# A graph network of four layers: the stretches between its gather passes rebuilt

### Which function is being tuned?

```python
x = layernorm(x + gat(x, L0))        # one attention layer, 4 heads of 64
x = layernorm(x + gin(x, L1))        # sum over neighbours, perceptron, layernorm
x = layernorm(x + gat_gat(x, L2))    # two attention layers, relu between
x = layernorm(x + relational(x, L3)) # 16 relations, weighted sum

def gat(x):                          # per head
    h = x @ W
    alpha = leaky_relu(a_src[src] + a_dst[dst], 0.2)
    w = softmax of alpha over the edges of one dst
    return segment_sum(w * h[src], dst) + bias

def gin(h):
    z = (1.0 + eps) * h + segment_sum(h[src], dst)
    z = relu(z @ W1 + b1) @ W2 + b2
    r = z + h
    ln = (r - mu) * rsqrt(var + 1e-5) * gamma + beta
    return relu(ln)
```

### Which lines change?

- Opening: a table's seven tiles are turned four and three into one PSUM bank each, and ScalarE empties a bank with one ACTIVATE. `pr.prepare` moves ahead of the wait for the block starts. Three of seven bias additions move ahead of the gates, a fourth among them.
- First gap: the first group of seven blocks is cut into two and five; ScalarE empties the product's PSUM in place of VectorE, two blocks behind its copies.
- The plain sum pass after it: the own rows are scaled and biased one group ahead inside the first four batches, which are unrolled (in the last pass too), in place of all seven groups at the start.
- Perceptron: statistics of the first norm follow each block; ScalarE applies both norms block by block between its copies; GpSimd multiplies by gamma and adds beta block by block; three buffers of rows in place of two; the projection follows four ticks behind in place of three.
- Second gap: the first rows are loaded ahead of the weights, and `pr.prepare` comes after the first average.

```diff
 def lay_out_and_project:
-    TURNS = 2
+    PARTS = ((0, 4), (4, CHUNKS))
   tensor, table(a):
-        for c in range(CHUNKS):
-            n = a * CHUNKS + c
-            if n >= TURNS:
-                pe.wait_ge(saved, n - TURNS + 1)
-            nc.tensor.transpose(p_tr[:, n % TURNS, 0:P], arr[:, a, c, :], ...).then_inc(turned, 1)
+        for i, (c0, c1) in enumerate(PARTS):
+            if a:
+                pe.wait_ge(saved, (a - 1) * 2 + i + 1)
+            for c in range(c0, c1):
+                last = nc.tensor.transpose(p_tr[:, i, (c - c0) * P:(c - c0 + 1) * P], ...)
+            last.then_inc(turned, 1)
   scalar, table(a):
-        for c in range(CHUNKS): ...
-            act.activation(OUTS[a][:, c * P:z], p_tr[:, n % TURNS, 0:z - c * P], ACT.Copy)
+        for i, (c0, c1) in enumerate(PARTS):
+            z = min(c1 * P, TILES if a >= 6 else STEPP)
+            act.wait_ge(turned, 2 * a + i + 1)
+            act.activation(OUTS[a][:, c0 * P:z], p_tr[:, i, 0:z - c0 * P], ACT.Copy)
   vector:
+    pr.prepare(dve)                       # ahead of the wait for bdone
     dve.wait_ge(bdone, 1)
...
-    pr.prepare(dve)                       # ahead of the wait for rows_in
...
+    for c in range(3):
+        add_bias(c)
     diagonals(0)
     for c in range(CHUNKS):
+        if c == 4:
+            add_bias(3)
...
-    for c in range(GROUPS):
+    for c in range(4, GROUPS):
+        add_bias(c)
     pr.split(dve)

 class Norm:
+    def stats_one(self, dve, w, b, y):
+        w.inc(dve.bn_stats(self.stats[:, b, :], y(b)))
+    def spread_end(self, dve, w, a, z):   # spread without its bn_stats
...
+    def apply_one(self, act, n, b, y):
+        act.wait_ge(self.coef_ok, n + 1)
+        act.activation(y(b), y(b), ACT.Identity, scale=self.inv[:, b:b + 1],
+                       bias=self.shift[:, b:b + 1]).then_inc(self.applied, 1)

 def aggregate:
   vector, turn(q, i, b), with q an integer:
+        if b1 is not None and isinstance(s, int) and s < BLOCKS:
+            if s % GROUP == GROUP - 3 and s // GROUP + 1 < GROUPS:
+                begin(s // GROUP + 1)
+            if s % GROUP == 0:
+                dve.wait_ge(begun, 2 + s // GROUP)
...
-        for c in range(GROUPS): ...       # scale and bias all seven groups
-        dve.wait_ge(begun, 1 + GROUPS)
-    with dve.Fori(0, LOOPS) as i:
+        begin(0)
+    for q in range(4):
+        turn(q, q // SLOTS, q % SLOTS)
+    with dve.Fori(0, LOOPS - 1) as i:

 def finish_first:
-    cuts = [(c * GROUP, (c + 1) * GROUP) for c in range(GROUPS)]
+    cuts = [(0, 2), (2, GROUP)] + [(c * GROUP, (c + 1) * GROUP) for c in range(1, GROUPS)]
   scalar, copies(c):
         for n in range(*cuts[c]):
             act.wait_ge(turned, n + 1)
-            if n >= TS:
-                act.wait_ge(mult, n - TS + 1)
             act.activation(xT[:, n % TS, :], p_t[:, n % TS, 0:DIM], ACT.Copy).then_inc(copied, 1)
+            if n >= 2:
+                evacuate(n - 2)
+    def evacuate(n):
+        act.wait_ge(mult, n + 1)
+        act.activation(g.sums[:, n, 0:DIM], p_y[:, n % TS, 0:DIM], ACT.Copy).then_inc(evac, 1)
   vector:
-        if c >= 2:
-            evacuate(c - 2)

 def finish_second:
   sync:
+    at.load(sp, 0)
     pr.load_weights(sp)
-    at.load(sp, 0)
   vector:
-    pr.prepare(dve)
     for c, (a, z) in enumerate(cuts):
...
         at.average(dve, w, c).then_inc(averaged, 1)
-        if c:
+        if c == 0:
+            pr.prepare(dve)
+        else:

 def perceptron:
+    NR = 3
+    LAG = 4
-    R = sb.sb("mlp_r", [P, 2, GROUP, DIM], FP32)
+    R = sb.sb("mlp_r", [P, NR, GROUP, DIM], FP32)
+   gpsimd:
+    for n in range(BLOCKS + 1):
+        if n < BLOCKS:
+            pool.wait_ge(ln1.applied, n + 1)
+            pool.tensor_tensor(r(n), r(n), vec[:, 1, :], ALU.mult).then_inc(scaled, 1)
+        if n:
+            pool.wait_ge(scaled, n)
+            pool.tensor_tensor(r(n - 1), r(n - 1), vec[:, 2, :], ALU.add).then_inc(shifted, 1)
   tensor:
-        if t >= 3:
-            pe.wait_ge(ln2.applied, t - 2)
...
+            if there(t - LAG) and k < GROUP:
+                pe.wait_ge(ln2.applied, m + 1)
                 pr.turn(pe, m, g.X[:, m, :])
   scalar, block k of tick t:
-        if k == 3 and one:
-            ln1.apply(act, t - 1, *span(t - 1), r)
+        if k and there(t - 1):
+            ln1.apply_one(act, t - 1, (t - 1) * GROUP + k - 1, r)
+        if k and there(t - 3):
+            ln2.apply_one(act, t - 3, (t - 3) * GROUP + k - 1, x)
...
-    if two:
-        ln2.apply(act, t - 2, *span(t - 2), x)
   vector, block k of tick t:
+        if there(t - 3):                  # ahead of the blocks
+            ln2.factors(dve, w, t - 3, *span(t - 3))
         if there(t):
             evacuate(n)
+            if k:
+                dve.wait_ge(evac, n)
+                ln1.stats_one(dve, w, n - 1, r)
         if k == 0 and there(t - 1):
             ln1.factors(dve, w, t - 1, *span(t - 1))
         if k == 2 and there(t - 2):
             add(t - 2)                    # waits for shifted
         if k == 3 and there(t + 1):
             keep(t + 1)
         if k == 4 and there(t - 2):
             ln2.spread(dve, w, *span(t - 2), x)
-        if k == 5 and one:
-            with_gamma(t - 1)
-        if k == 6 and one:
-            with_beta(t - 1)
-            add(t - 1)
```

More of the change, by code:

```diff
@@ L368, in table @@
                 def table(a):
[L369 to L373, removed]
+                    for i, (c0, c1) in enumerate(PARTS):
+                        z = min(c1 * P, TILES if a >= 6 else STEPP)
+                        act.wait_ge(turned, 2 * a + i + 1)
+                        act.activation(OUTS[a][:, c0 * P:z], p_tr[:, i, 0:z - c0 * P],
                                        ACT.Copy).then_inc(saved, 1)
@@ L498, in _, with add_bias @@
                 dve.wait_ge(const, 10)
+                def add_bias(c):
+                    dve.wait_ge(pr.turned, (c + 1) * GROUP)
+                    dve.tensor_tensor(g.X[:, group_of(c), :], g.X[:, group_of(c), :],
+                                      bias_sb[:, :].unsqueeze(1).to_broadcast([P, GROUP, DIM]),
+                                      ALU.add).then_inc(biased, 1)
+                dve.wait_ge(bias_in, 16)
+                for c in range(3):
+                    add_bias(c)
                 diagonals(0)
@@ L556, in spread @@
             .then_inc(self.var_ok, 1)
+    def stats_one(self, dve, w, b, y):
+        w.inc(dve.bn_stats(self.stats[:, b, :], y(b)))
+    def spread_end(self, dve, w, a, z):
+        w.settle(dve)
+        for b in range(a, z):
+            w.inc(dve.bn_aggr(self.mv[:, b, :], self.stats[:, b, :]))
+        w.settle(dve)
+        dve.tensor_scalar(self.std[:, a:z], self.mv[:, a:z, 1], LN_EPS, None, ALU.add)\
+            .then_inc(self.var_ok, 1)
+    def apply_one(self, act, n, b, y):
+        act.wait_ge(self.coef_ok, n + 1)
+        act.activation(y(b), y(b), ACT.Identity, scale=self.inv[:, b:b + 1],
+                       bias=self.shift[:, b:b + 1]).then_inc(self.applied, 1)
     def root(self, act, n, a, z):
@@ L1281, in _ @@
                             by_act.indices(act, i, BY_ACT[i])
[L1282 to L1284 removed]
+                        if first <= u < first + GO:
+                            by_act.bring(act, i, (u - first) * SHARE, min((u - first + 1) * SHARE, P))
+                        if u == first + GO:
                             room(act, u + 1)
@@ L1325, in make_onehot, with begin @@
                                           ALU.is_equal, ALU.mult).then_inc(onehot_ok, 1)
+                def begin(c):
+                    own = into[:, group_of(c), 0:DIM]
+                    dve.scalar_tensor_tensor(
+                        out=own, in0=own, scalar=one_eps[:, 0:1],
+                        in1=bias[:, :].unsqueeze(1).to_broadcast([P, GROUP, DIM]),
+                        op0=ALU.mult, op1=ALU.add).then_inc(begun, 1)
                 def turn(q, i, b, last=False):
@@ L1347, in _ @@
                     dve.wait_ge(begun, 1)
[L1348 to L1353, removed]
-                    dve.wait_ge(begun, 1 + GROUPS)
-                with dve.Fori(0, LOOPS) as i:
+                    begin(0)
+                for q in range(4):
+                    turn(q, q // SLOTS, q % SLOTS)
+                with dve.Fori(0, LOOPS - 1) as i:
                     for b in range(SLOTS):
-                        turn(i * SLOTS + b, i, b)
-                for b in range(PEELED):
-                    turn(LOOPS * SLOTS + b, LOOPS, b, last=b == PEELED - 1)
+                        turn(i * SLOTS + (4 + b), i, b)
+                for q in range((LOOPS - 1) * SLOTS + 4, BATCHES):
+                    turn(q, q // SLOTS, q % SLOTS, last=q == BATCHES - 1)
 class Attended:
@@ L1448, in finish_first @@
     with Memory(nc) as sb:
-        cuts = [(c * GROUP, (c + 1) * GROUP) for c in range(GROUPS)]
```

(74 more changed lines are left out.)

79 lines of the change are left out of this document (33 added, 46 removed).

### What did one profiled run look like?

One profiled execution on the slowest core, in us unless ns is written; L12 is line 12 of the kernel. 1 busy time (PEld: TensorE's weight loads), 2 busy tenths in 40 slices (PEclk: granted clock), 3 DMA queues, 4 the chain that ended last, 5 costly groups with the idle time before them and its releaser, 6 DMA issues. The chain is left out here.

```text
span 6744.3 us, 115386 instructions
## 1 busy us (share of the span) xinstructions
PE 4684.8 (69%) x15413; PEld 3010.4 (45%) x15413; DVE 4348.5 (64%) x15043; ACT 3136.4 (47%) x12043; POOL 4090.9 (61%) x4303
## 2 busy tenths in 40 slices
PE   5777777555655566777777677777789998555554
PEld 4444444343434344444444444444544444334433
DVE  4888888855555566887877777788871001555555
ACT  3777777510000015888888577787853332000000
POOL 2777777347777732777777277777720002777776
PEclk8777777778787877777777777777789999877787
DMA  5555555333333322544545444554544444333334
GB/s 164 158 164 164 162 163 163 114 92 112 111 111 112 111 62 75 140 140 140 140 140 140 132 137 139 140 142 138 140 150 161 162 152 138 110 112 111 111 111 122
DMA packets 459776, 891.78 MB, mean 132 GB/s; under 512 B 96962, under 2 KB 292494, under 8 KB 459182
## 3 DMA queue, kind: packets, MB, share of 16 engines
q0 software_dynamic: 204336, 574.37, 30.9%
q1 hardware_dynamic: 239233, 300.19, 13.6%
q10 hardware_dynamic: 15628, 11.14, 0.6%
HBM read 710.63 MB, written 168.96 MB: 130 GB/s over the span
## 5 line engine op out<-in xcount | busy, mean ns | idle before, releaser
L867 POOL DMA_INDIRECT sb_a_rows<-gat_rows,sb_src_rows x2623 | 2499.5, 953 | 1217.6 <-issue 1201.9
L984 ACT ACTIVATE sb_a_rows<-sb_a_rows,sb_a_ex 128x65 f32<-128x65 f32 x10548 | 2547.0, 335 | 5.7
L954 PE MATMUL ps_a_psum<-sb_a_rows,sb_a_onehot 128*128 128x268 f32 x5274 | 2011.3, 529 | 408.4 <-DVE sb_a_onehot L996 241.7
L1309 PE MATMUL ps_a_psum<-sb_a_rows,sb_a_onehot 128*128 x3516 | 1175.5, 491 | 883.0 <-ACTq L1294 564.4
L954 PEld LDWEIGHTS ps_a_psum<-sb_a_rows,sb_a_onehot 128*128 128x128 f32 x5274 | 1230.9, 255 | 941.5 <-DVE sb_a_onehot L996 671.5
L1309 PEld LDWEIGHTS ps_a_psum<-sb_a_rows,sb_a_onehot 128*128 128x128 f32 x3516 | 808.9, 243 | 1250.0 <-issue 1118.5
L1253 POOL DMA_INDIRECT sb_a_rows<-relation_rows,sb_tile_rows x810 | 767.9, 948 | 980.6 <-POOLq L2070 733.0
L1015 DVE TENSOR_TENSOR sb_sums<-sb_sums,ps_a_psum 128x268 f32 x2460 | 1053.6, 428 | 36.4 <-PE ps_a_psum L954 22.3
L1253 POOL DMA_INDIRECT sb_a_rows<-node_rows,sb_tile_rows x810 | 773.1, 954 | 309.0 <-issue 278.3
L996 DVE TENSOR_SCALAR sb_a_onehot<-sb_iota_f,sb_place 128x128 f32<-128x128 f32 x2637 | 811.3, 308 | 48.3 <-issue 47.1
L1680 PE MATMUL ps_rel_py<-sb_rel_w,sb_rel_xt 128*128 128x512 f32 x1568 | 683.4, 594 | 0.5 <-ACT sb_rel_xt L1688 0.5
(11 more groups left out here) (207 smaller groups left out, 3412.9 us busy)
## 6 DMA issues: line engine op xcount, KB each, us to landing
relation_rows<-sb_rel_out SPq DMA_DIRECT2D x98, 1024.0 KB, 4.4
sb_a_turned<-edge_to_node SPq DMA_DIRECT2D x118, 480.0 KB
sb_a_rows<-gat_rows,sb_src_rows POOLq DMA_INDIRECT x2623
sb_a_sp_held<-gat_rows SPq DMA_DIRECT2D x1792, 1.0 KB
sb_a_places<-places_in_block SPq DMA_DIRECT2D x59, 480.0 KB
edge_to_node<-sb_a_turned SPq DMA_DIRECT2D x59, 480.0 KB
sb_a_sp_held<-node_rows SPq DMA_DIRECT2D x1664, 1.0 KB
sb_a_sp_held<-relation_rows SPq DMA_DIRECT2D x1664, 1.0 KB
```

Of the source, the lines that this page charges most:

```text
L867: pool.indirect_dma_start(out=G[:, q % SLOTS, k, :], out_offset=None, in_=g.table, in_offset=bass.IndirectOffsetOnAxis(ap=g.rows[:, q * K ...
L954: nc.tensor.matmul(p_sum[:, k % OHS, 0:ROW], onehot[:, k % OHS, :], G[:, b, k, :], start=True, stop=True).then_inc(summed, 1)
L984: last = act.activation(part, part, ACT.Copy, scale=ex[:, b, k * HEADS + h:k * HEADS + h + 1])
L1309: nc.tensor.matmul(p_sum[:, k % OHS, 0:DIM], onehot[:, k % OHS, :], flat(G[:, bass.ds(slot[k], 1), :]), start=True, stop=True).then_inc(su ...
```

### What were the times without the change?

| engine | busy us | share of the span |
|---|---|---|
| TensorE (PE) | 4684.8 | 69% |
| VectorE (DVE) | 4348.5 | 64% |
| GpSimd (POOL) | 4090.9 | 61% |
| ScalarE (ACT) | 3136.4 | 47% |

### What happened to the run time?

Change in run time: -1.1%.

The kernel after the change takes 6679.1 us (median; 6676.6 to 6683.3). The kernel before, measured beside it, takes 6752.2 us (6744.8 to 6764.2). The ratio is 0.9891, 95% interval 0.9874 to 0.9908: 73.1 us less. The profiled execution after took 6683.3 us.

A forecast was written before the change was run, and what follows sets the result against it. Stretches between gather passes of fixed length set the gain: opening 13, first gap 25, perceptron 36 and second gap 1 us sum to 75 us less. Predicted 6677 us, 8 times in 10 between 6645 and 6712.

The forecast's parts named there:

- The first gap: Between gather passes: with ScalarE emptying PSUM and a two-block first group, 11 us a group, 25 us less over the gap.
- The opening: Before the first gather: tables turned into banks halve VectorE's 19.48 us wait, four bias adds move; 13 us less, not 17.
- the bias additions moved into waits: Start of kernel: four of seven bias adds (7.8 us) move into waits, with TensorE's projections and last row store limiting the end.
- The perceptron: Stretch before the second attention pass: ticks of 24.18 us fall to an estimated 17 to 20 us; 36 us less.
- a fourth tail tick: End of the perceptron stretch: one more tail tick, subtracted from the gain over six ticks; no separate size given.
- gamma and beta leave VectorE: Perceptron tick: two operations of 2.02 us each move from VectorE to GpSimd, helping ticks reach 17 to 20 us.
- The second reason: Perceptron tick: statistics by block fill VectorE's waits for TensorE, helping ticks reach 17 to 20 us; no separate size.
- The strongest rival: Perceptron and opening: GpSimd's 98 small operations hold VectorE off SBUF, ticks 30 us or more, about 6775 us; slower given 0.02.
- Passes of unchanged length: Gather passes: assumed to keep their length, so what a stretch between them loses leaves the total.
- 1 us from the second gap: Second gap between gather passes: the change there saves 1 us.

### Why the forecast came out where it did

The main cause: three stretches between the gather passes became shorter, the opening by 18.1 us, the first gap by 24.2 and the perceptron by 32.8 (75.1 us together), and the passes behind them, which start when the stretch ends, kept their length to within 0.8 to 5.9 us. Each was tested by undoing a part: with VectorE emptying PSUM in the gap again, the gap was 20.4 us longer; with the tables turned tile by tile again, the first gather came 13.0 us later; with gamma and beta back on VectorE the perceptron was 15.5 us longer, and with ScalarE's norms applied seven in a row 22.0 us longer. The total, 73.1 us less, lies close to the 75 us forecast, but that is in part luck: two of its three terms were off in opposite directions, and one mechanism of the third gave nothing.

**The first gap (forecast 25 us, measured 24.2): right.** It was said that VectorE, emptying PSUM for TensorE between two averages, made a group last 16 us instead of 10, and that ScalarE could empty instead. The groups came 10.3 to 12 us apart after the change, and 15.9 to 16.8 apart when that part alone was undone. In one such group of 16.75 us TensorE waited 6.4 us for VectorE to empty, and VectorE 5.1 us for TensorE's products. What remains, 24.2 - 20.4 = 3.8 us, is left for the short first group; no run shows that share by itself.

**The opening (forecast 13 us, measured 18.1): too small.** It was said that turning the tables four and three to a bank would save half of VectorE's wait of 19.48 us for the first gate product. The product came 13.2 us earlier (70.28 against 83.45 us), and with the tables alone put back it was at 83.44 again: the transfers by tile, each waiting for ScalarE to empty a slot, had cost 13 us, not 9.7. The step that missed is what was halved: the eight tables together fell from 27.7 to 14.7 us, nearly half, but the forecast halved only VectorE's wait of 19.48 us, which begins when some of them are done, while what all eight save comes off its end. The forecast also held that the bias additions moved into waits would not count in full, as TensorE's projections and the last store would limit the end. That holds: the seven additions took 13.65 us behind the gates, four of them (7.8 us) moved away and the preparation came earlier, and 18.1 - 13.0 = 5.1 us came of it. Before, VectorE's first operation of the next pass (a memset) started 13.3 us behind the issue of the last store of rows; after the change it starts 8.3 us behind it, and it did so too when the tables put back had made both 13 us later. That store is the limit now.

**The perceptron (forecast 36 us, measured 32.8): too large, and one of its reasons fell.** A tick was forecast at 17 to 20 us and lasts 20.5, and a fourth tail tick was counted as a loss. Six ticks of 20 to 17 us would give 25 to 43 us before that loss, so 36 us needed a tick near 17. Both terms were off, and the errors partly cancelled: the six ticks, taken between VectorE's first emptyings of the seven groups' products, gave 25.3 us, and the tail behind them, up to the next pass, became 7.2 us shorter in spite of its fourth tick (68.6 to 61.4). Two reasons were given for the tick. That gamma and beta leave VectorE is true: back on VectorE they made the tick 23.7 us. The windows of one tick show why this is not the full price of two operations of 2.02 us; they are, in order, of the kernel before, of the changed kernel, and of the changed kernel with gamma and beta back on VectorE (columns as in the page: length, busy of PE, PEld, DVE, ACT, POOL, granted clock, DMA share, GB/s):

```profile
2498.02:2522.20 24.18, 17.71 (x79) 14.26 (x78) 17.42 (x47) 13.47 (x40) 0.00 (x0) 0.83 0.00 1
```

```profile
2484.61:2505.05 20.44, 17.28 (x85) 14.70 (x84) 14.13 (x44) 14.29 (x44) 13.31 (x15) 0.92 0.14 48
```

```profile
2493.42:2517.14 23.72, 17.77 (x85) 14.61 (x84) 17.34 (x46) 14.29 (x44) 0.00 (x0) 0.93 0.12 41
```

VectorE loses 3.2 us of work in a tick (17.34 to 14.13) and the tick 3.3. A tick is TensorE's work and its waits: 17.3 us of work and one wait of 3.2 us for ScalarE's copy of the hidden rows at the tick's head, 20.5 us together; with gamma and beta back on VectorE, 17.8 us and waits of 5.9; before the change, 17.7 us and waits of 6.5. So 17 us would have needed a TensorE without waits. In the tick of the changed kernel the waits listed for TensorE, VectorE and ScalarE include

```profile
PE ps_mlp_pz L1882 <- ACT sb_mlp_ht L1909: 3.2, 1, 3.2
```

```profile
DVE sb_mlp_r L1945 <- PE ps_mlp_pz L1882: 5.6, 3, 3.0
```

```profile
ACT sb_mlp_n_std L585 <- DVE sb_mlp_n_std L574: 2.9, 1, 2.9
```

(us in total, times, longest us). VectorE works 14.1 us of the 20.5 and does not fill the tick, but it is still in the chain: ScalarE, for whose copy TensorE waits 3.2 us, has itself waited 2.9 us for the variance with which VectorE ends the tick before. In the tick before the change TensorE's longest idle time ended where ScalarE's seven applications of the second norm did, and these had waited for VectorE:

```profile
2500.51 3.55 ACT L574 ACTIVATE sb_x<-sb_x,sb_mlp_n_shift,sb_mlp_n_inv 128x256 f32<-128x256 f32 x7 [4.15 <-DVE sb_mlp_n_shift L566]
...
2504.16 0.66 PE L1813 MATMUL ps_mlp_pt<-sb_ident,sb_sums 128*128 128x128 f32 x2 [4.82 <-issue]
```

The second reason, that the first norm's statistics done block by block fill VectorE's waits for TensorE, gave nothing: with the statistics done by group again the tick stayed at 20.4 us. They do fill waits, as VectorE waits 5.6 us of a tick for TensorE with them by block and 7.5 us with them by group, but the tick does not follow. Over the whole stretch undoing them cost 3.9 us (188.4 us, against 181.3 to 184.5 in four runs that left this stretch as it is); where these came from is not shown.

What the forecast left out is worth more: ScalarE applying both norms block by block between its copies. With the seven applications in a row again, 3.55 us at a stretch on ScalarE, as this line of that run shows,

```profile
2498.39 3.55 ACT L580 ACTIVATE sb_x<-sb_x,sb_mlp_n_shift,sb_mlp_n_inv 128x256 f32<-128x256 f32 x7
```

ticks lasted 21.8 to 23.1 us, VectorE's addition waited for GpSimd, whose input now came in one lump, and the last such wait in the tail was 6.74 us: 22.0 us in all. Of these, 18.3 us came in the tail, where TensorE's projection waited behind each seven applications and a group took 13.3 to 13.5 us against 8.4 to 8.5; the six ticks took only 3.4 us more. So a tail of four ticks without the order by block is longer (79.6 us) than the tail of the kernel before (68.6). In the longest of those ticks TensorE's busy time was 19.24 us at a mean granted clock of 0.85, against 17.29 at 0.92; how much of the 22 us is the clock and how much the waits was not separated. The single undoings (15.5, 22.0 and 3.9 us) add up to more than the 32.8 us gained, so their shares overlap and cannot be added.

**The strongest rival (GpSimd's small operations hold VectorE off SBUF; ticks of 30 us, 6775 us): real, but small.** In a tick of the changed kernel, GpSimd and then VectorE:

```profile
2504.64 0.73 POOL L1861 TENSOR_TENSOR sb_mlp_r<-sb_mlp_r,sb_mlp_vec 128x256 f32<-128x256 f32 x1 [1.31 <-ACT sb_mlp_r L580]
2505.33 2.51 POOL L1864 TENSOR_TENSOR sb_mlp_r<-sb_mlp_r,sb_mlp_vec 128x256 f32<-128x256 f32 x1
2507.80 0.72 POOL L1861 TENSOR_TENSOR sb_mlp_r<-sb_mlp_r,sb_mlp_vec 128x256 f32<-128x256 f32 x1
2508.49 2.51 POOL L1864 TENSOR_TENSOR sb_mlp_r<-sb_mlp_r,sb_mlp_vec 128x256 f32<-128x256 f32 x1
```

```profile
2507.51 0.41 DVE L566 BATCH_NORM_STATS2 sb_mlp_n_stats<-sb_mlp_r 128x6 f32<-128x256 f32 x1
2507.85 2.56 DVE L1940 TENSOR_TENSOR sb_mlp_r<-sb_x,sb_mlp_vec 128x1792 f32<-128x1792 f32 x1
2510.33 0.41 DVE L1945 TENSOR_TENSOR sb_mlp_r<-sb_mlp_r,ps_mlp_pz 128x256 f32<-128x256 f32 x1
```

VectorE's operation of 2.02 us takes 2.56 us when a small one of GpSimd (2507.80) has begun just ahead of it, and GpSimd's next (2508.49) ends only 0.6 us behind the end of VectorE's. VectorE loses 0.2 to 0.5 us at each such meeting, with operations of 0.7 us; GpSimd loses 1.8 us (2.51 - 0.73), and has the time: it is busy for 13.3 us of the tick. Before, in the first gap, the same engine's scalings of 3.2 us each cost VectorE 2.9 us (4.91 against 2.02). The Trainium skill, SBUF — State Buffer, "Who interferes with whom", says that a VectorE instruction with two SBUF inputs contends with a GpSimd instruction that reads SBUF, and that the one issued first is served whole; the trace agrees, with 0.73 us become 2.51 beside VectorE's product.

**Passes of unchanged length, and 1 us from the second gap.** The second gap gave 0.6 us (84.3 to 83.7), which is no gain that these runs can tell: with the same code it took 82.3 to 88.1 us in seven traces. The passes were taken as fixed, and in time they are, as far as these runs can tell: with the plain sum passes put back as before, the kernel took 6671.1 us, ratio 0.9889 (0.9872 to 0.9905) against 0.9891. The new sum pass took 1020.7 to 1026.1 us in six traces and the old one 1019.7 and 1021.2 in two, so a loss of up to 5 us stays open.

### What carries over to other kernels?

Between two passes with a barrier, look for the engine that is both a consumer and a servant: VectorE emptying PSUM for TensorE between its own steps cost about 6 us in each of the later groups. Where several engines pass blocks along in a tick, order each engine's work by block, and look at the tail as well as at the tick: seven short operations in a row on ScalarE cost more (22 us, 18 of them in the tail) than all that VectorE handed over (15.5 us). Before counting an operation moved "into a wait" as a gain, check that the wait is one that the length of the tick hangs on: VectorE's waits shrank from 7.5 to 5.6 us, and the tick stayed.

### What was not expected of the hardware?

- A 2 us operation of VectorE with two SBUF inputs also holds up GpSimd's issue of a gather: 0.95 us became 1.69 to 2.75 us, at each of the seven operations. The Trainium skill, SBUF — State Buffer, "Who interferes with whom", reports `tensor_tensor` as not stalling such a DMA; the operation here was a `scalar_tensor_tensor`, and for it the measurement decides.
- Seven such operations spread out cost no less in held-up issues than seven back to back (7.4 to 9.9 us against 6.1 and 6.3): each one catches one gather, so spreading them does not avoid the meeting.
- The mean granted clock of TensorE in a tick of the perceptron rose from 0.83 to 0.92 when the tick went from 24.2 to 20.5 us, with TensorE's busy time nearly the same (17.7 and 17.3 us). The length of the tick alone does not go with it: with gamma and beta back on VectorE a tick of 23.7 us had 0.93. TensorE's longest idle time in these ticks was 4.8, 3.2 and 3.7 us.
